# Latent cross attention of a twelve-sublayer decoder: a core of its own, with fp32 scores of two heads on two halves of the array

## The edit

The attention of this sublayer gets a stage of its own (`lc_`). Queries and keys are stored and loaded once, in fp32, with the two heads of a group on partitions 0 to 63 and 64 to 127. ScalarE rounds them to bf16 for pass A, whose two heads are two matmuls of 64 rows, and whose maxima VectorE takes in one instruction of 128x1024. For a key tile each head's score is one bf16 matmul of 64 rows that adds the negated row maxima (two bf16 parts, multiplied by ones), and one fp32 matmul of 64 rows. Two key tiles alternate between two pairs of PSUM banks, and one exponential of 128x1024 covers both heads. The values are weighed for two key tiles in a row. Of every third key tile VectorE adds one head's weights and GpSimd the other's; GpSimd adds the rest. The maxima no longer pass through DRAM. In the projection stage queries and keys are only evacuated and stored, as the values are.

```diff
+def latent_core_stage(k, q_store, k_store, values, nk, scale, att_of):
+    nc = k.nc
+    HEADS, D, nq = 2, 64, S
+    GROUPS = H // HEADS
+    nqt, nkt, nwide = nq // P, nk // P, nk // BANK
+    SLOTS = HEADS * nqt
+    PAIRS = [(qi, c) for qi in range(nqt) for c in range(nwide)]
+    NP, AHEAD = len(PAIRS), 3
+    RING, V_RING, TILES = 4, 2, 6
+    A0, B0, ACC, SIDE = 0, 2, 6, 7
+    QUARTERS = 4
+    QUARTER = nq // QUARTERS
+    ROW_PARTS = 2
+    assert NP == nkt and nkt % TILES == 0 and nkt % 2 == 0
+    def strip(j):
+        return slice(j * D, (j + 1) * D)
+    def on_vector(i):
+        return i % 3 == 2
+    vector_tiles = [i for i in range(nkt) if on_vector(i)]
...
+        q_tile = [sb(f"q{r}", [P, nq]) for r in range(RING)]
+        k_tile = [sb(f"k{r}", [P, nk]) for r in range(RING)]
+        v_tile = [sb(f"v{r}", [P, nkt, P]) for r in range(V_RING)]
+        q_round, k_round = sb("q_round", [P, 2, nq], BF16), sb("k_round", [P, 2, nk], BF16)
+        max_row, ones_row = sb("max_row", [P, 2, nq], BF16), sb("ones_row", [P, P], BF16)
+        weights = sb("weights", [P, TILES, HEADS, nq])
+        totals = sb("totals", [P, 2, HEADS, nq])
+        sums, inverse = sb("sums", [P, 2, nq]), sb("inverse", [P, nq])
+        part_max, row_max = sb("part_max", [P, 2, SLOTS, nwide]), sb("row_max", [P, 2, SLOTS])
+        negative, max_parts = sb("negative", [SLOTS, P]), sb("max_parts", [SLOTS, ROW_PARTS, P], BF16)
...
+        def pair_at(b, g, i):
+            p = i + AHEAD
+            return (*later(b, g, 1 + p // NP), p % NP)
...
+            def row(b, g):
+                if before(b, g, 1):
+                    sync.wait_ge(set_up, 1)
+                sync.wait_ge(row_made, at(b, g, 1, 1))
+                for j in range(HEADS):
+                    for p in range(ROW_PARTS):
+                        sync.dma_start(max_row[j * D + p:j * D + p + 1, g % 2, :].rearrange("o (i t) -> o i t", t=P),
+                                       max_parts[j * nqt:(j + 1) * nqt, p, :]).then_inc(row_in, 16)
...
+            def pass_a(b, g, p):
+                qi, c = PAIRS[p]
+                if p == 0:
+                    pe.wait_ge(rounded, at(b, g, 2, 2))
+                if not (before(b, g, 1) and p == 0):
+                    pe.wait_ge(a_taken, at(b, g, NP, p))
+                qs, keys = slice(qi * P, (qi + 1) * P), slice(c * BANK, (c + 1) * BANK)
+                for j in range(HEADS):
+                    mm = nc.tensor.matmul(k.ps[:, A0 + j, :], q_round[strip(j), g % 2, qs], k_round[strip(j), g % 2, keys], start=True, stop=True)
+                mm.then_inc(a_ready, 1)
+            def turn(b, g):
+                pe.wait_ge(row_done, at(b, g, 1, 1))
+                if not before(b, g, 2):
+                    pe.wait_ge(inverted, at(b, g, QUARTERS, -QUARTERS))
+                nc.tensor.transpose(k.ps[0:SLOTS, SIDE, 0:P], row_max[:, g % 2, :], k.ident[:, :]).then_inc(turned, 1)
+            def scores(b, g, i):
+                if i == 0:
+                    pe.wait_ge(loaded[g % RING], loads_done(b, g))
+                    pe.wait_ge(row_in, 16 * HEADS * ROW_PARTS * at(b, g, 1, 1))
+                if not (before(b, g, 1) and i < 2):
+                    pe.wait_ge(exp_done, at(b, g, nkt, i - 1))
+                out = [k.ps[:, B0 + (i % 2) * HEADS + j, 0:nq] for j in range(HEADS)]
+                for j in range(HEADS):
+                    nc.tensor.matmul(out[j], ones_row[strip(j), :], max_row[strip(j), g % 2, :], start=True, stop=False)
+                for j in range(HEADS):
+                    mm = nc.tensor.matmul(out[j], k_tile[g % RING][strip(j), i * P:(i + 1) * P], q_tile[g % RING][strip(j), :], start=False, stop=True)
+                mm.then_inc(s_ready, 1)
+            def weigh(b, g, i):
+                pe.wait_ge(exp_done, at(b, g, nkt, i + 1))
+                if i == 0:
+                    pe.wait_ge(v_loaded[g % V_RING], v_done(b, g))
+                    if not before(b, g, 1):
+                        pe.wait_ge(acc_copied, at(b, g, 1, 0))
+                for j in range(HEADS):
+                    mm = nc.tensor.matmul(k.ps[strip(j), ACC, 0:nq], v_tile[g % V_RING][:, i, strip(j)], weights[:, i % TILES, j, :],
+                                          start=i == 0, stop=i == nkt - 1, tile_position=(0, j * D))
+                mm.then_inc(pv_done, 1)
+            def spread(b, g, negated):
+                pe.wait_ge(row_made, negated)
+                pe.wait_ge(added_by_pool, at(b, g, nkt, nkt))
+                pe.wait_ge(added_by_vector, at(b, g, len(vector_tiles), len(vector_tiles)))
+                for j in range(HEADS):
+                    mm = nc.tensor.matmul(k.ps[strip(j), SIDE, 0:nq], k.ones[:, 0:D], totals[:, g % 2, j, :], start=True, stop=True,
+                                          tile_position=(0, j * D))
+                mm.then_inc(sums_ready, 1)
+            for p in range(NP):
+                pass_a(0, 0, p)
+            turn(0, 0)
+            for p in range(AHEAD):
+                pass_a(0, 1, p)
+            pe.wait_ge(set_up, 1)
+            def group(b, g):
+                last, following = later(b, g, -1), later(b, g, 1)
+                for i in range(nkt):
+                    scores(b, g, i)
+                    pair = pair_at(b, g, i)
+                    if exists(*pair[:2]):
+                        pass_a(*pair)
+                    if i == 0 and exists(*last):
+                        weigh(*last, nkt - 2)
+                        weigh(*last, nkt - 1)
+                    elif i % 2 == 0 and i:
+                        weigh(b, g, i - 2)
+                        weigh(b, g, i - 1)
+                    if i == 2 and exists(*last):
+                        spread(*last, at(b, g, 1, 1))
+                    if i == nkt - AHEAD and exists(*following):
+                        turn(*following)
...
+            def round_operands(b, g):
+                act.wait_ge(loaded[g % RING], loads_done(b, g))
+                if not before(b, g, 2):
+                    act.wait_ge(a_ready, at(b, g, NP, -NP))
+                nc.scalar.activation(q_round[:, g % 2, :], q_tile[g % RING][:], ACT.Copy).then_inc(rounded, 1)
+                nc.scalar.activation(k_round[:, g % 2, :], k_tile[g % RING][:], ACT.Copy).then_inc(rounded, 1)
+            def copy_sums(b, g):
+                act.wait_ge(pv_done, at(b, g, nkt, nkt))
+                if not before(b, g, 2):
+                    act.wait_ge(normed, at(b, g, 1, -1))
+                nc.scalar.activation(sums[:, g % 2, :], k.ps[:, ACC, 0:nq], ACT.Copy).then_inc(acc_copied, 1)
+            round_operands(0, 0)
+            round_operands(0, 1)
+            def group(b, g):
+                for i in range(nkt):
+                    if not (before(b, g, 1) and i < TILES):
+                        act.wait_ge(pv_done, at(b, g, nkt, i + 1 - TILES))
+                        act.wait_ge(added_by_pool, at(b, g, nkt, i + 1 - TILES))
+                        act.wait_ge(added_by_vector, at(b, g, len(vector_tiles), len([x for x in vector_tiles if x <= i - TILES])
+                                                        if i >= TILES else len([x for x in vector_tiles if x <= i + nkt - TILES]) - len(vector_tiles)))
+                    act.wait_ge(s_ready, at(b, g, nkt, i + 1))
+                    nc.scalar.activation(weights[:, i % TILES, :, :], k.ps[:, B0 + (i % 2) * HEADS:B0 + (i % 2 + 1) * HEADS, 0:nq], ACT.Exp,
+                                         scale=scale).then_inc(exp_done, 1)
+                    if i == 1 and exists(*later(b, g, -1)):
+                        copy_sums(*later(b, g, -1))
+                    if i == 5 and exists(*later(b, g, 2)):
+                        round_operands(*later(b, g, 2))
...
+            def maxima(b, g, p):
+                qi, c = PAIRS[p]
+                if p == 0 and not before(b, g, 2):
+                    dve.wait_ge(turned, at(b, g, 1, -1))
+                dve.wait_ge(a_ready, at(b, g, NP, p + 1))
+                own = part_max[:, g % 2, qi:SLOTS:nqt, c]
+                nc.vector.reduce_max(own, k.ps[:, A0:A0 + HEADS, :], AX).then_inc(a_taken, 1)
+                if p == NP - 1:
+                    dve.wait_ge(a_taken, at(b, g, NP, NP))
+                    nc.vector.reduce_max(row_max[:, g % 2, :], part_max[:, g % 2, :, :], AX).then_inc(row_done, 1)
+            def negate(b, g):
+                dve.wait_ge(turned, at(b, g, 1, 1))
+                if not before(b, g, 1):
+                    dve.wait_ge(row_in, 16 * HEADS * ROW_PARTS * at(b, g, 1, 0))
+                nc.vector.tensor_scalar(max_parts[:, 0, :], k.ps[0:SLOTS, SIDE, 0:P], -1.0, None, ALU.mult).then_inc(high_made, 1)
+                nc.vector.tensor_scalar(negative[:, :], k.ps[0:SLOTS, SIDE, 0:P], -1.0, None, ALU.mult).then_inc(high_made, 1)
+                dve.wait_ge(high_made, at(b, g, 2, 2))
```

(182 more changed lines are left out.)

## What the kernel has to compute

```python
# x = ctx_1024: (4, 1024, 256), latents = the decoder's x: (4, 512, 256)
heads, dim_head = (16, 64)
x = layer_norm(x, ln_m_g, ln_m_b)
lat = layer_norm(latents, ln_l_g, ln_l_b)
q = lat @ Wq                                   # 256 -> 1024
kv = jnp.concatenate([x, lat], axis=1) @ Wkv   # 1536 keys, 256 -> 2048
k, v = jnp.split(kv, 2, axis=-1)
dots = jnp.einsum('bhid,bhjd->bhij', q, k) * dim_head ** (-0.5)
attn = jax.nn.softmax(dots, axis=-1)
out = jnp.einsum('bhij,bhjd->bhid', attn, v)
return out_of_heads(out) @ Wout
```

## Where the time went without the edit

| what | before |
|---|---|
| median of three runs | 5450.16 us |
| the profiled execution, span | 5453.5 us |
| TensorE, VectorE, ScalarE, GpSimd busy over the span | 4470.3, 3008.7, 2794.5, 1691.7 us |
| exponentials of the stage (L693, 128x512) | 768, 455.5 us busy |
| fills of the stage (L676, 128x512) | 768, 460.3 us busy |
| score matmuls (L630, bf16) | 2304, 382 ns each from start to end |
| pass A matmuls (L560, bf16) | 768, 391 ns each from start to end |

### Its profile

How to read it: one execution, slowest core, us unless ns; L and a number is a source line. 1 busy time by engine, 2 the same in 40 slices (tenths; PEclk the granted TensorE clock), 3 DMA queues, 4 the chain that set the end, 5 groups by cost and what they waited for, 6 DMA issues and landing times. The chain is left out here.

```text
span 5453.5 us, 72915 instructions
## 1 busy us (share of the span) xinstructions
PE 4470.3 (82%) x20471; PEld 2052.5 (38%) x20471; DVE 3008.7 (55%) x6900; ACT 2794.5 (51%) x5841; POOL 1691.7 (31%) x1362
## 2 busy tenths in 40 slices
PE   8779663847799956794898899999998869669986
PEld 5322553745322255323343233333334544312223
DVE  4567564036488522677653555555552247558875
ACT  3447221322366722472444477777774226339993
POOL 2112141121201111121442477777775111300001
PEclk9679876978799977896999899999999889769998
DMA  8544102520823254542545544444430055644421
GB/s 301 137 106 111 54 2 63 189 79 1 283 52 95 56 202 157 175 111 85 184 175 195 128 105 100 102 103 109 109 91 18 34 161 129 206 132 108 109 62 37
DMA packets 534966, 634.87 MB, mean 116 GB/s; under 512 B 84644, under 2 KB 441748, under 8 KB 522180
## 3 DMA queue, kind: packets, MB, share of 16 engines
q1 hardware_dynamic: 527168, 595.62, 38.7%
q0 software_dynamic: 6384, 32.61, 1.9%
q10 hardware_dynamic: 1068, 2.66, 0.2%
HBM read 399.52 MB, written 217.45 MB: 113 GB/s over the span
## 5 line engine op out<-in xcount | busy, mean ns | idle before, releaser
L828 POOL TENSOR_TENSOR la_core_weight_sums<-la_core_weight_sums,la_core_weights 128x1024 f32<-128x1024 f32 x320 | 752.3, 2351 | 140.2 <-ACT la_core_weights L693 132.6
L734 DVE TENSOR_REDUCE la_core_part_max<-ps 128x1 f32<-128x512 f32 x768 | 518.9, 681 | 499.6 <-PE ps L560 499.0
L630 PE MATMUL ps<-la_core_q,la_core_k 128*128 128x512 bf16 x2304 | 624.5, 382 | 13.5 <-ACT ps L676 10.3
L693 ACT ACTIVATE la_core_weights<-ps 128x512 f32<-128x512 f32 x768 | 455.5, 593 | 293.3 <-PE ps L630 293.3
L218 POOL TENSOR_TENSOR proj_parts<-proj_rest,proj_parts 128x512 bf16<-128x512 f32 x240 | 303.8, 1273 | 663.5 <-ACT proj_parts L169 663.0
L676 ACT ACTIVATE ps<-la_core_tops 128x512 f32<-128x512 f32 x768 | 460.3, 599 | 57.9 <-DMA la_core_tops<-la_core_max_rows 57.9
L593 PE MATMUL ps<-la_core_weights,la_core_v 128*64 128x512 f32 x1536 | 414.0, 617 | 0.0
L630 PEld LDWEIGHTS ps<-la_core_q,la_core_k 128*128 128x128 bf16 x2304 | 195.0, 98 | 485.1 <-ACT ps L676 302.5
L734 DVE TENSOR_REDUCE l1x_core_part_max<-ps 128x1 f32<-128x512 f32 x512 | 316.7, 681 | 83.7 <-PE ps L558 77.1
L206 DVE CAST proj_parts<-proj_full 128x512 bf16<-128x512 f32 x240 | 168.0, 700 | 313.8 <-ACT proj_full L181 158.2
L730 DVE CUSTOM_DVE_ANT_0 l3x_core_unused<-ps,l3x_core_mask_q 128x512 f32<-128x512 f32 x512 | 330.6, 686 | 7.4 <-DVE l3x_core_row_max L738 4.9
(11 more groups left out here) (460 smaller groups left out, 8487.2 us busy)
## 6 DMA issues: line engine op xcount, KB each, us to landing
la_core_k<-latent_k_parts SPq DMA_DIRECT2D x128, 384.0 KB
latent_k_parts<-proj_parts SPq DMA_DIRECT2D x96, 384.0 KB, 2.6
cf_w<-in_L1f_w SPq DMA_DIRECT2D x32, 1024.0 KB, 6.9
values<-proj_value SPq DMA_DIRECT2D x112, 256.0 KB, 3.1
latent_values<-proj_value SPq DMA_DIRECT2D x96, 256.0 KB, 3.0
la_core_q<-latent_q_parts SPq DMA_DIRECT2D x192, 128.0 KB
la_core_v<-latent_values SPq DMA_DIRECT2D x32, 768.0 KB, 5.5
k_parts<-proj_parts SPq DMA_DIRECT2D x56, 384.0 KB, 2.6
```

The costliest lines, as they stand in the source:

```text
L630: mm = nc.tensor.matmul(out, k_stack[r][:, kp, j, ks], q_stack[r][:, p, j, qs], start=False, stop=False, skip_group_check=True)
L693: nc.scalar.activation(weights[:, (g * NS + s) % WEIGHTS, qs], k.ps[:, B0 + (g * NS + s) % B_BANKS, qs], ACT.Exp, scale=scale).then_inc(ex ...
L734: nc.vector.reduce_max(out, scores, AX).then_inc(a_taken, 1)
L828: nc.gpsimd.tensor_tensor(total, total, own, ALU.add).then_inc(added, 1)
```

## Expected

The prediction took a loop of TensorE and ScalarE to bound the 32 groups before, and TensorE after. Savings of 157 us (groups), 25 (start) and 20 (projections) sum to 202 us: 5250 us, range 5160 to 5345 us.

## Timing with the edit

New time over old: 0.9692, so faster.

The kernel after takes 5281.01 us (median of four runs, 5278.05 to 5285.31); the ratio to the kernel before is 0.9692, 95% interval 0.9678 to 0.9706. That is 169 us less, inside the predicted range (5160 to 5345 us), 31 us above the predicted 5250 us. The profiled execution has a span of 5283.5 us against 5453.5 us.

What follows compares the result with a forecast made beforehand.

Steps and rivals of the forecast that it cites:

- TensorE sets the pace after the change: In the 32 groups: with ScalarE at some 15 us a group, TensorE's matmuls cost 2.2 us a tile, 26.4 us a group.
- matmuls on the two 64-row halves of the array run at the same time: In each key tile: row halves overlap; otherwise 3.44 us a tile, 42 us a group, about 5635 us; chance of slower 0.10.
- a loop of TensorE and ScalarE: Kernel before, per key tile: two exponentials and two fills take ScalarE about 2.4 us; a tile comes about every 2.84 us.
- TensorE waits 0.81 us for a fill before the scores: Kernel before, each key tile: TensorE idles 0.81 us until ScalarE's fill is done; the change takes the fills away.
- The 32 groups: Latent attention groups: from 34.9 to 30 us each, saving 4.9 x 32 = 157 us.
- 27.5 us of work: TensorE per group after the change: 26.4 us of tiles, about 27.5 with the sums and the transpose.
- 2.5 us of waits: Per group: added because GpSimd and VectorE run near the pace and pass A has only one pair of banks.
- the values at 0.88 us a tile: The value matmuls on TensorE in each key tile: 0.88 us of the 2.2 us a tile.
- The start of the stage: Ahead of the groups, 59 us: loses a DRAM hop, half the bytes and half the maxima, 25 us less.
- The projections: Projection stage, bound by TensorE (393 of 416 us busy, clock 1.00): 20 us less at most.

## Afterwards

### Why the prediction was right, and where a step of it failed

**The direction and its main cause.** The prediction was that TensorE sets the pace after the change and that matmuls on the two 64-row halves of the array run at the same time. The trace after shows it: two 64-row fp32 score products pass in 0.86 us, and two 64-row bf16 matmuls span 0.39 us, as long as one of 128 rows did. This sharing of the array is the main cause of the gain. With the two fp32 scores of a tile spread over all 128 rows, so that they can't share it (each then adds both heads' scores), the kernel took 5643 us in one run: 362 us more than the 5281 us of the kernel after, and 191 us more than the kernel before. By its trace the lost overlap costs 330 us (0.86 us in each of 384 tiles) and changes of shape that this edit adds some 115; waits that went away take back 79. From start to start the traces put the change of a pair of key tiles down to the scores (2.60 to 2.16 us), pass A, the bf16 products for the row maxima (1.06 to 0.53 us), and the values (2.02 to 1.87 us). Times 192 pairs that is -84, -102 and -29 us. Against it stand new waits of TensorE, 1.75 us a group for VectorE and 0.72 for the row of maxima, +79 us, and a longer transpose, +6. The sum is about -129 us, 35.06 to 31.04 us for a full group. Measured were -119 us for all 32: part of pass A (49 of 768 matmuls before, 16 of 384 pairs after) runs ahead of them, which takes some 9 us off its share. That pass A gained by the same sharing is read from the starts of the matmuls; no run took it away there.

The Trainium skill, TensorE: Matmul & The Clock Gate, Part 3: Packing small matmuls, says that matmuls in distinct row groups run concurrently. The trace agrees, for 64 rows in bf16 (0.39 us for two) and in fp32 (0.86 us for two).

**The step that failed: what bounded the kernel before.** The prediction read a loop of TensorE and ScalarE, in which TensorE waits 0.81 us for a fill before the scores, and took ScalarE off the path as the first thing that the change brings. TensorE did not wait. These are its matmuls of one key tile of the kernel before, up to the next one's start:

```profile
3502.55 0.82 PE L630 MATMUL ps<-la_core_q,la_core_k 128*128 128x512 bf16 x3
3503.20 0.38 PE L560 MATMUL ps<-la_core_k,la_core_q 128*128 128x512 bf16 x1
3503.42 0.81 PE L630 MATMUL ps<-la_core_q,la_core_k 128*128 128x512 bf16 x3
3504.07 0.38 PE L560 MATMUL ps<-la_core_k,la_core_q 128*128 128x512 bf16 x1
3504.38 1.08 PE L593 MATMUL ps<-la_core_weights,la_core_v 128*64 128x512 f32 x4
3505.39 0.27 PE L572 MATMUL ps<-ident,la_core_row_max 128*8 128x128 f32 x1
```

Its starts in a tile stand 0.65, 0.22, 0.65, 0.31 and 1.01 us apart, which is the whole 2.84 us, and each distance is the streaming of the matmuls plus at most 0.16 us. With the 768 fills left out of the kernel before, ScalarE was busy for 2451 us instead of 2795, and the time was 5449.4 us, a ratio of 0.9994 (0.9984 to 1.0004), and the tile stayed at 2.84 us. The 0.81 us stood on a weight-load row: it is the idle time of the loader while matmuls stream, and it stood there without fills too. The sum survived this error, since it was made from TensorE's new work and the measured old pace, and not from the wait.

**The 32 groups, 157 us forecast, 119 measured.** A full group took 31.0 us and not 30. The forecast had 27.5 us of work and 2.5 us of waits. The waits came out at 2.5 us: 1.75 for VectorE, as forecast for the one pair of banks of pass A, and 0.72 for the row of maxima, which the forecast did not name, so that its exact size is luck. The miss is in the work, 28.6 us: twelve tiles at 2.28 us (a plain pair has 4.57 us of work, not 4.4) and 1.2 us for the sums of the weights and the transpose. The term that was too small is the values at 0.88 us a tile beside pass A at 0.21. In the kernel before the next matmul starts 1.01 us after the values. In the kernel after TensorE loses about 0.27 us a pair in going from 64-row scores to the value matmuls and back (0.32 instead of 0.21 us after pass A, 1.87 instead of 1.71 us after the values). The Trainium skill, TensorEngine Tiling (Array Packing), Key Properties, says that changing the tiling mode drains TensorE; the trace agrees, with 0.1 to 0.2 us a change. The other 0.41 us of a plain pair (4.98 us) is TensorE waiting for VectorE, since the two pass A blocks of a pair follow each other at 1.29 us when nothing waits, and the maxima of 128x1024 take 1.23 us plus the way there and back. With maxima over half of the keys a plain pair took 4.56 us and the kernel 5235.7 us, 45 us less than the kernel after.

**Two key tiles at a time.** The change weighs the values for two key tiles in a row, and the prediction gave this part no price. It saves one change of shape and back per pair and brings the wait for VectorE: with the values weighed one key tile at a time the kernel took 5244.2 us, 37 us less than the 5281 us.

**The start and the projections.** The start of the stage was forecast at 25 us less, for one DMA hop, half the bytes and half the maxima, and fell by 20 (61.4 to 41.3 us). From the last evacuation to the first pass A matmul the trace has 8.3 us less. From there to the transpose it has 8 us more, where the forecast had a gain: twelve maxima stand 1.93 us apart, each waiting for its own pass A on the one pair of banks, where 24 smaller ones followed each other at 0.60 us. From the transpose to the first exponential, where the maxima went through DRAM before, it has 19.8 us less (27.2 to 7.4 us). The projections were forecast at 20 us less at most and fell by 28 (414.8 to 387.3 us). TensorE is busy there in all of 386 us, at a granted clock of 1.00. Before, it waited 19.7 us for ScalarE's evacuations, and ScalarE had the splitting into bf16 parts to do as well; that the splitting was the cause is read from these waits, and no run tried it. The two misses offset each other to within 3 us.

**What stays open.** The sublayers after the changed one took 7 us less in the profiled execution. No run was made for this; between the kernel after and the one with maxima over half of the keys, which are alike in these sublayers, they differ by 3.5 us.

### What to carry to other kernels

Before a wait is called the bound, add up the starts of the engine's own instructions over one period: a gap on the weight-load rows is no gap of the matmuls, and an engine whose busy time falls by 343 us, as ScalarE's did without the fills, may give back nothing. Two products of 64 rows in two halves of the array cost the time of one, in fp32 too (0.86 us, against 1.92 us when both went over all 128 rows, of which 0.2 is a change of shape), but count 0.1 to 0.2 us for each change between shapes, and space the products that share one pair of PSUM banks so that their reader is done in between. Batching work to save such changes can cost more than it saves, as the pairing of the value tiles did here.

### What the runs showed of the hardware that was not expected

Changing the shape of the matmuls has a price of its own. Score matmuls of 64 rows and value matmuls of 64 columns cost 0.10 us one way and 0.16 us the other; scores over 128 rows between matmuls of 64 rows cost 0.10 us going in and 0.2 us coming out, some 115 us over the 384 tiles of that run. The type is not what costs: from 64-row bf16 to 64-row fp32 matmuls and back the starts stand 0.22 and 0.86 us apart, with nothing added. The kernel before paid 0.10 and 0.15 us a tile as well, from 128-row bf16 matmuls to values of 64 columns and back.

An addition of VectorE with both inputs in SBUF took 0.67 us, and up to 1.67 us when GpSimd was at work on tiles in SBUF at the same time. In this stretch of the kernel after it ends 0.55 us after GpSimd's run of additions, which began at 3402.65 and lasted to 3408.89; all 30 of the 128 such additions that took over 0.9 us end 0.55 us after an instruction of GpSimd:

```profile
3402.65 6.24 POOL L1190 TENSOR_TENSOR lc_totals<-lc_totals,lc_weights 128x1024 f32<-128x1024 f32 x3 [1.44 <-DVE lc_totals L1139]
...
3408.19 1.25 DVE L1139 TENSOR_TENSOR lc_totals<-lc_totals,lc_weights 128x512 f32<-128x512 f32 x1
```

The Trainium skill, SBUF — State Buffer, Summary: rules for kernel authors, says that such a VectorE instruction and a GpSimd instruction that reads SBUF block each other, the second to issue waiting for the first; the trace agrees. The trace shows the waiting of VectorE alone, and no run was made to tell this cause from another.
